# Channel stage: x2 summed nine tiles ahead, gates two tiles sooner, gather loads spread over four tiles

### What does this kernel compute?

```python
# x1 is x after layer 0's conv; layer 0's ffn adds y, and x2 = x1 + y
x3 = x2 + blur4x4(layernorm_over_channels(x2))        # depthwise, pad (2, 1)
t = layernorm_over_channels(tokens(x3))               # 4096 tokens of an image
logits = t @ gate_w.T + gate_b                        # 64 experts
probs = softmax(logits, axis=tokens)
topv, topi = top_k(probs, 8)                          # 8 tokens for every expert
pooled = sum_k(t[topi] * topv)                        # then two layers for each expert
out = x3 + scatter_add(topi, expert_out * topv)
```

### What does the change do?

Four things move in the channel stage. GpSimd adds y nine tiles ahead, not seven, and the x1 load is issued eleven tiles ahead, not nine, with the wait for the gates at tile c-5. TensorE multiplies the gates of tile c-4 at even steps, and DVE makes the logits of tile c-5 at odd steps; both used c-6 at even steps. The selection's steps all come one step sooner. The eight indirect loads of the chosen rows, issued together at step 8, are issued two at a time at steps 7 to 10.

```diff
@@ -364,14 +364,14 @@
 
 
 
-        LOGITS_AT = {(2 * q + 6) % PT: q for q in range(IMG_TILES)}
+        LOGITS_AT = {(2 * q + 5) % PT: q for q in range(IMG_TILES)}
         QUARTER = T // 4
-        PART_TOP_AT = {9: 0, 13: 1, 1: 2, 5: 3}
-        MASK_AT = {9: 0, 10: 1, 11: 2, 12: 3}
-        TOP_AT, EXP_AT, PLACE_AT, MARK_AT, GATHER_AT, CHOSEN_AT, SUM_AT, POOLED_AT, STORE_AT = 5, 6, 6, 8, 8, 12, 13, 14, 14
+        PART_TOP_AT = {8: 0, 12: 1, 0: 2, 4: 3}
+        MASK_AT = {8: 0, 9: 1, 10: 2, 11: 3}
+        TOP_AT, EXP_AT, PLACE_AT, MARK_AT, GATHER_AT, CHOSEN_AT, SUM_AT, POOLED_AT, STORE_AT = 4, 5, 5, 7, (7, 8, 9, 10), 11, 12, 13, 13
 
         def pipeline_c(eng, step):
-            pipeline(eng, step, 2 * PT, PT, 7, PT)
+            pipeline(eng, step, 2 * PT, PT, 9, PT)
 
         def wait_c(eng, s, r, c, **kw):
             wait(eng, s, r, c, unroll=2 * PT, **kw)
@@ -384,7 +384,7 @@
         def coming_pair(r, c):
 
             m = c % PT
-            pair = 2 * r + c // PT - (1 if m < 6 else 0)
+            pair = 2 * r + c // PT - (1 if m < 5 else 0)
             return (pair if not isinstance(r, int) or 0 <= pair < PAIRS else None), m
 
 
@@ -982,12 +982,15 @@
                     for img in range(2):
                         sp.dma_start(rows_c[img * E:(img + 1) * E, k, :], root_dram[k, img, :].partition_broadcast(E))\
                           .then_inc(rows_c_loaded[k], 16)
-                if has(9) and c >= -1:
-
-                    if not isinstance(r, int) or c >= 7:
-                        wait_c(sp, gated, r, c - 7)
+                if has(11) and c >= -3:
+
+                    if not isinstance(r, int) or c >= 5:
+                        wait_c(sp, gated, r, c - 5)
                         sp.sem_inc(passed, 1)
-                    load(r, c + 9)
+                    if not isinstance(r, int) or c >= -3:
+                        wait_c(sp, x2_ready, r, c + 3)
+                        sp.sem_inc(passed, 1)
+                    load(r, c + 11)
                 if has(PT - c % PT) and c % PT < IMG_TILES and c >= 0:
 
                     if not isinstance(r, int) or c >= PT:
@@ -1002,7 +1005,7 @@
                            else prob_dram[bass.ds(pair, 1), :, :].rearrange("a p n -> p (a n)"))
                     sp.dma_start(dst, prob[:]).then_inc(prob_stored, 16)
 
-            pipeline(sp, step, 2 * PT, PT, 9, PT)
+            pipeline(sp, step, 2 * PT, PT, 11, PT)
             for k in range(4):
                 sp.wait_ge(x3_stored[k], 16 * (TILES // 4))
             sp.wait_ge(prob_stored, 16 * PAIRS + 16)
@@ -1023,9 +1026,9 @@
 
             def step(r, c, has):
                 pair, m = pair_of(r, c)
-                if has(-6) and c % 2 == 0:
-
-                    n = c - 6
+                if has(-4) and c % 2 == 0:
+
+                    n = c - 4
                     wait(pe, logits_ready, r, n // 2 - 1, unroll=PT)
                     for img in range(2):
                         wait_c(pe, x3_ready, r, n + img)
@@ -1152,9 +1155,9 @@
                         wait_c(pool, minus_ready, r, c + 5)
                         pool.tensor_tensor(shift_c[:, c % 4, :], minus_c[:, k, :], root[:, c % 4, 0:SUB], ALU.mult)\
                             .then_inc(shift_c_ready, 1)
-                if has(7):
-
-                    n = c + 7
+                if has(9):
+
+                    n = c + 9
                     if n % PT < 2:
                         b = 2 * (n // PT) + n % 2
                         alone(pool, y_loaded[b % 4], 16 * IMG_TILES * (r + b // 4 + 1))
@@ -1164,14 +1167,16 @@
                     y_rows = y_ring[:, n // PT % 2 * 2 + n % 2, :].rearrange("p (s r) -> p r s", r=IMG_H)[:, rows, :]
                     pool.tensor_tensor(x_rows, x_rows, y_rows, ALU.add).then_inc(x2_ready, 1)
                 pair, m = pair_of(r, c)
-                if pair is not None and m == GATHER_AT:
-
-                    alone(pool, row_ready, pair + 1)
-                    for k in range(4):
-                        alone(pool, token_stored[k], 16 * 4 * (pair + 1))
-                    if not isinstance(pair, int) or pair:
-                        alone(pool, pool_step, 9 * pair)
-                    for k in range(8):
+                if pair is not None and m in GATHER_AT:
+                    part = GATHER_AT.index(m)
+
+                    if part == 0:
+                        alone(pool, row_ready, pair + 1)
+                        for k in range(4):
+                            alone(pool, token_stored[k], 16 * 4 * (pair + 1))
+                        if not isinstance(pair, int) or pair:
+                            alone(pool, pool_step, 9 * pair)
+                    for k in range(2 * part, 2 * part + 2):
                         pool.indirect_dma_start(
                             out=chosen_rows[:, k, :], out_offset=None, in_=token_dram[(c // PT - 1) % 2][:, :],
                             in_offset=bass.IndirectOffsetOnAxis(ap=row[:, k:k + 1], axis=0)).then_inc(rows_landed, 16)
@@ -1296,13 +1301,13 @@
                 if coming is not None and m in PART_TOP_AT:
                     k = PART_TOP_AT[m]
                     alone(dve, logits_ready, 8 * coming + 2 * k + 2)
-                    dve.max(part_top[:, k, :], logits[:, (c - 6) // PT % 2, k * QUARTER:(k + 1) * QUARTER])\
+                    dve.max(part_top[:, k, :], logits[:, (c - 5) // PT % 2, k * QUARTER:(k + 1) * QUARTER])\
                        .then_inc(part_top_ready, 1)
                 if not late and has(0):
                     add_blur()
-                if has(-6) and c % 2 == 0:
-
-                    n = c - 6
+                if has(-5) and c % 2 == 1:
+
+                    n = c - 5
                     q = LOGITS_AT[c % PT]
                     if q == 0:
                         if not isinstance(coming, int) or coming:
@@ -1310,7 +1315,7 @@
                     wait_c(dve, gated, r, n + 1)
                     wait(dve, rows_c_loaded[n // 2 % 2], r, n // 4, per=32, unroll=PT // 2)
                     dve.sem_inc(passed, 1)
-                    dve.tensor_tensor(logits[:, (c - 6) // PT % 2, q * TOK:(q + 1) * TOK], p_gates, rows_c[:, n // 2 % 2, :],
+                    dve.tensor_tensor(logits[:, (c - 5) // PT % 2, q * TOK:(q + 1) * TOK], p_gates, rows_c[:, n // 2 % 2, :],
                                       ALU.mult).then_inc(logits_ready, 1)
                 pair, m = pair_of(r, c)
                 if pair is not None:
```

### Where does the old version spend its time?

How to read it: one execution, slowest core, us unless ns; L and a number is a source line. 1 busy time by engine, 2 the same in 40 slices (tenths; PEclk the granted TensorE clock), 3 DMA queues, 4 the chain that set the end, 5 groups by cost and what they waited for, 6 DMA issues and landing times. The chain is left out here.

```text
span 5168.9 us, 76836 instructions
## 1 busy us (share of the span) xinstructions
PE 4348.0 (84%) x15697; PEld 2390.1 (46%) x15697; DVE 4088.4 (79%) x12864; ACT 1702.2 (33%) x3755; POOL 2077.1 (40%) x2516
## 2 busy tenths in 40 slices
PE   8999999999999999999969848777776777744777
PEld 4444444444444444444434316555555555522333
DVE  8999999999999999999968647878787888851444
ACT  2222222222222222222217636455554554520000
POOL 3333333333333333333310008777777777730000
PEclk9999999999999999999989968898898988867666
DMA  2333333333333333333349997677676676759899
GB/s 75 109 110 94 109 93 110 92 110 98 104 109 93 108 94 109 93 108 108 95 153 372 399 360 235 218 235 239 221 242 224 225 247 215 233 174 365 351 413 388
DMA packets 497497, 973.39 MB, mean 188 GB/s; under 512 B 111216, under 2 KB 113712, under 8 KB 484848
## 3 DMA queue, kind: packets, MB, share of 16 engines
q1 hardware_dynamic: 492528, 960.58, 55.9%
q0 software_dynamic: 4608, 9.58, 0.7%
HBM read 530.62 MB, written 439.35 MB: 188 GB/s over the span
## 5 line engine op out<-in xcount | busy, mean ns | idle before, releaser
L546 PE MATMUL psum<-basis,herm 128*128 128x512 f32 x4608 | 2147.1, 593 | 0.0
L546 PEld LDWEIGHTS psum<-basis,herm 128*128 128x128 f32 x4608 | 819.8, 191 | 738.0 <-issue 672.0
L702 DVE SCALAR_TENSOR_TENSOR basis<-z,basis 128x512 f32<-128x512 f32 x1792 | 1128.0, 676 | 0.0
L597 ACT ACTIVATE z<-psum 128x512 f32<-128x512 f32 x256 | 153.0, 597 | 1937.2 <-PE psum L532 1937.2
L625 POOL TENSOR_TENSOR rstd<-var_eps,minus_half 128x4 f32<-128x4 f32 x512 | 680.3, 1329 | 40.2
L623 POOL TENSOR_TENSOR var_eps<-moments,eps_t 128x4 f32<-128x4 f32 x256 | 140.9, 550 | 1338.9 <-DVE moments L680 963.5
L1059 PE MATMUL psum<-band,blur_in 128*128 128x320 f32 (+4 forms) x2944 | 667.8, 381 | 0.0
L1059 PEld LDWEIGHTS psum<-band,blur_in 128*128 128x128 f32 x2944 | 545.8, 211 | 114.1 <-issue 23.1
L1093 ACT ACTIVATE blur_in<-blur_in,shift_c,root 128x128 f32<-128x128 f32 x1024 | 421.5, 482 | 452.4 <-POOL shift_c L1153 452.3
L675 DVE BATCH_NORM_STATS2 sub_stats<-psum 128x6 f32<-128x128 f32 x2048 | 452.2, 283 | 2.9 <-PE psum L563 1.7
L1149 POOL TENSOR_TENSOR root<-var_sum,half 128x8 f32<-128x8 f32 (+1 forms) x263 | 424.5, 1614 | 1.8 <-POOL minus_c L1143 0.9
(11 more groups left out here) (139 smaller groups left out, 5252.1 us busy)
## 6 DMA issues: line engine op xcount, KB each, us to landing
chunk<-wx_dram SPq DMA_DIRECT2D x40, 2048.0 KB, 19.7
token_dram<-tokens SPq DMA_DIRECT2D x256, 260.0 KB, 5.0
x_in<-in_x_dram SPq DMA_DIRECT2D x256, 256.0 KB, 3.0
x_dram<-x SPq DMA_DIRECT2D x256, 256.0 KB, 2.0
rstd_rows<-rstd_dram SPq DMA_DIRECT2D x256, 256.0 KB, 3.4
wx_dram<-wx SPq DMA_DIRECT2D x32, 2048.0 KB, 6.6
y_dram<-chunk SPq DMA_DIRECT2D x32, 2048.0 KB, 18.7
x_ring<-x_dram SPq DMA_DIRECT2D x256, 256.0 KB, 4.2
```

What stands on the lines that cost most here:

```text
L546: mm = pe.matmul(p_conv[c % 2][:], herm[:, k, :], basis[:, c % 2, k, :], start=(k == 0), stop=(k == DEG))
L702: dve.scalar_tensor_tensor(basis[:, k, d, :], z2[:, k, :], float(CENTRE[d]), basis[:, k, d - 2, :], ALU.subtract, ALU.mult).then_inc(basis ...
```

### How long did it take before?

| what | before |
|---|---|
| median of 3 runs | 5206.05 us (5200.95 to 5208.97) |
| profiled execution | 5170.72 us, its span 5168.9 us |
| PE busy | 4348.0 us (84%) |
| DVE busy | 4088.4 us (79%) |
| POOL busy | 2077.1 us (40%) |
| ACT busy | 1702.2 us (33%) |
| 3500 to 4000 us (channel stage): DVE, POOL, PE busy of 500 | 404.90, 366.43, 359.89 us |
| the same: granted TensorE clock | 0.89 |

### What happened to the run time?

Run time went up by 6.0%.

The changed kernel takes 5511.5 us (median of four runs, 5510.4 to 5520.4), where the kernel before took 5203.5 us (median of four) beside it: 5.97% slower, ratio 1.0597 with a 95% interval of 1.0578 to 1.0615. The forecast was slower, 5264 us; the loss of 308 us is over five times as large as the 58 us forecast.

The account below looks back on a forecast made before the run. One DVE chain was taken to pace the channel stage, 5.92 us per blurred tile. Gather waits removed (-64 us) and gate waits added (+136 us), less a little for loop ends, gave about +60 us: 5264 us, 8 in 10 between 5175 and 5345.

Parts of the forecast that it names:

- gates in front of the turns: TensorE, channel stage: gate products waiting for the previous tile's logits delay the turned x3; about 8.5 us a pair, +136 us.
- The wait for one turn: DVE after the logits of every second tile: about 1.9 us of waiting for the turned x3 can follow.
- Four to five waits a pair: DVE, channel stage: of eight places a pair where it can wait for the turned x3, some 4 to 5 remain.
- a small wait: DVE waiting for the blur, which ends 4.48 us after the logits; counted within the 8.5 us a pair.
- The index search and the replacement: DVE work behind the logits: with two masks, said to hide about half of the eight waiting places a pair.
- The wait for the broadcast rows: DVE in front of the logits: the rows have one step less to arrive; left at zero net.
- The gain: DVE waits after GpSimd's gather, 4.0 us a pair: two loads a tile and earlier y remove nearly all, -64 us.
- The loop ends: Channel stage: loop ends hide one of the waiting places, so a little is taken off the added waiting.
- strongest way to the other side: TensorE's order costs little because DVE finds other work; only the gather's 4.0 us come off, giving 5140 us.

### Why was the prediction right in its direction and wrong in its size?

The prediction said 5264 us, a loss of 58 us, because TensorE's gate products would stand in the way of the turns; the loss was 308 us. The time went mainly into VectorE (DVE) waiting for TensorE: for the turned x3 and for the blur, which stood on TensorE's list behind gate products that waited for DVE.

**The main cause was named: gates in front of the turns.** TensorE takes the gate products first in each even step, and they wait for DVE to empty their one PSUM bank, which now happens only at the end of DVE's step just before. The turned x3, the turned x2 and the blur, all of which DVE needs next, come behind them. DVE waited 97 times and 239.2 us for the turn (6.1 us before) and 105.3 us for the blur (45.5 before). With the gate part of the change alone (gates and logits at their new tiles, the selection a step sooner) the kernel was 6.4% slower than the one before, 333 us; with the same part and the gate products moved behind the blur in TensorE's step, 2.25%, 117 us. So 216 of the 333 us are the order of TensorE's list.

**The step that failed is the size of that term.** The prediction put it at 8.5 us a pair of images, 136 us. The two waits rose by 292.9 us, 18.3 us a pair. Four things made the difference:

- The wait for one turn was taken as 1.9 us, from a place where TensorE had idled for 0.31 us and the gates took 1.08 and the turn 0.75 us. In the changed kernel TensorE idles for 4.3 us there on average (303.3 us in 70 waits from 3400 to 4400 us), the gates mostly take 1.97 and the turn 1.13 us, and a wait is 239.2 / 97 = 2.47 us.
- Four to five waits a pair were expected; there are 97 / 16 = 6.1.
- The blur was named as a small wait, but 4.5 waits of 1.9 us are 8.5 already, so the sum held nothing for it. The wait for it rose by 59.8 us, 3.7 us a pair.
- The index search and the replacement (4.4 us each) were said to hide theirs. They hide the turn, but the step behind each begins with the blur's add, and the blur is TensorE's last. It was taken to end 4.48 us after the logits; in one step of the changed kernel it ended 7.06 us after them, and DVE waited 2.42 us behind a search of 4.42 us. Behind the replacement of the same pair it waited 2.22 us.

TensorE's lower clock has a share in how long these waits are: the granted clock from 3400 to 4400 us fell from 0.89 to 0.79. After one idle time of 3.63 us the gates took 1.97 us, where 1.08 was usual before, and the granted clock while they and the turn ran (3767.0 to 3769.8 us) was 0.50, the 1.2 GHz level; from 3772 to 3774 us, after 5 us of work, it was 1.00, the 2.4 GHz level. The Trainium skill says in "TensorE: Matmul & The Clock Gate", Part 1, that "the default state is throttled, and activity releases the throttle"; the trace agrees, with 0.50 after the idle time and 1.00 after the work. But the clock is not the main cause: with eighteen small products put ahead of six of the eight waits of a pair the granted clock was 0.90, 44 of 70 pairs of gate products ran in under 1.2 us, DVE's wait for the blur fell to 21.6 us and that for the turn only to 202.6, and the kernel was still 5.55% slower than the one before, against 5.97% (59 us less by time).

**The wait for the broadcast rows was set to zero net, and it wasn't.** The logits moved one DVE step towards the rows, whose load is issued at the earliest when the add of the step just before has ended. DVE's wait in front of the logits rose from 96.8 to 160.0 us. With the gate part alone and its products behind the blur it was 207.5 us, and these +110.7 us are nearly the whole of the 117 us that this kernel lost. In that trace, wherever the logits waited for more than 0.5 us between 3400 and 4400 us, the gates had been done for 4.9 us or longer, so the rows are what was missing; that is read from the trace, and no run hastened the rows alone. It is the second cost, and it hides behind the first: with the eighteen small products the wait was 197.5 us, and with the gate products of the changed kernel behind the blur 295.1 us.

**The gain was sized right and did not arrive.** The prediction took 64 us off, as GpSimd would no longer issue the eight gather loads in one go. With the gate part undone and all else kept, the two waits behind the gather fell by 65.6 us. But that kernel was 1.66% slower than the one before, 85 us: GpSimd waited for the next pair's y, the chosen rows' root came late, and DVE waited 136.3 us for it, 9.6 before. The prediction had no term for GpSimd's own lateness. In the changed kernel DVE is late itself and waits 11.3 us for the root; of the two waits behind the gather, that for the turned x2 fell by 27.0 us and that for the blur rose. A direction that came out right so rests on the gate term alone: the other half of the change, forecast as a gain, was a loss too when run by itself.

**The loop ends were right in kind.** One of the waits was said to be hidden there, and half a microsecond a pair, 8 us, was taken off; the 28.4 us that DVE waited at them before are gone.

**Where the sum stands.** In the traces +233.1 (turn), +59.8 (blur), +63.2 (logits), -27.0 (x2), -28.4 (loop ends), +1.7 (root) and +32.3 us of DVE work, for which the prediction had no term, make 334.7 of 341.7 us. The prediction's strongest way to the other side, 5140 us, asked that DVE find other work behind the logits; the search, the replacement and the masks gave it some, but not enough to cover the blur.

### What carries over to other kernels?

When work moves earlier on one engine, look at what stands behind it in that engine's list: an instruction that waits for engine B holds up everything that B will want next, and putting it at the end of the step was worth 4.2% here. Size a new wait with rows in which the engine had idled as long as it will, not with rows of an engine at work: the trace of the kernel before had such rows at its loop ends, as at 3564.41 us, where after 2.71 us without work the gates took 1.69 and the turn 1.13 us. And when a wait goes, check the next one on the same engine before counting the gain: here, with the gate products of the changed kernel moved behind the blur, 338 us of waits went and the trace became 171 us shorter.

### What did the runs show of the hardware?

- The clock can fall in the middle of the work that follows a wait. With eighteen small products ahead of a wait, TensorE then idled for 3.37 us; the granted clock was 0.92 while the gates ran (1.13 us, near the 1.08 of the 2.4 GHz level) and 0.50, the 1.2 GHz level, while the turn ran right behind them (1.13 us, against 0.75 before). In the changed kernel, after 3.63 us of idling, it was 0.50 from the gates on, and they took 1.97 us.
- Some DVE instructions took longer at unchanged work. The masks' mean went from 1237 to 1352 ns with the median at 1216 and 1215 ns; for one instruction of 128x1 elements the mean went from 182 to 656 ns with the median at 198 and 200 ns, and its longest took 1412 ns. So a part of each was slow, not all. Together they are 15 of the 32.3 us by which DVE's busy time grew; why was not followed up.
